# Attention with a mixture of experts: token lists by matmuls of marks, four gather buffers, a new order of the attention's operations, and a quarter of the next expert weights loaded early

### Which function is being tuned?

```python
xn = layernorm(x)                                   # x: (8, 2048, 2048) f32, one sequence per core
# attention: 16 heads of 128, causal
q, k, v = xn @ Wq.T + bq, xn @ Wk.T + bk, xn @ Wv.T + bv
attn = softmax(q @ k.T / sqrt(128), causal) @ v     # per head
a = attn @ Wo.T + bo
# mixture of 8 experts, the best 2 of each token
logits = xn @ router_w + router_b
w, chosen = softmax over the top 2 logits
comb[t] = sum over the chosen e of w[t, e] * silu(xn[t] @ expert_w[e] + expert_b[e])   # expert_w: (8, 2048, 2048)
y = xn + comb @ proj_w + proj_b
f = norm_w * y / sqrt(mean(y * y) + 1e-6)
out = x + a + f
```

### What does the change do?

- The token list is made on the chip. For each of the two choices VectorE marks, for each token tile, the slot's row within its tile (128 columns, f32) and the slot's tile (40 columns with the token's number in its tile, 40 with the tile's number); 32 f32 matmuls of 128x80 add them up in PSUM after the 31st v group, and VectorE makes the list from them. The 32 indirect scatters, the clearing of the list in DRAM and its read are gone. The marks lie in the input buffers `xt`, which are free by then.
- The gather has four buffers in place of two.
- Three windows shrink from 135 to 108 units of schedule, and the four phases grow by as much in sum.
- In phases 0 to 2 the weights of expert 0 for the next phase are loaded when 16 tiles of the phase are done, those of expert 1 when 32 are. In the window only experts 2 to 7 are loaded. The waits of the matmuls on the weights count the three DMAs.
- TensorE issues the scores of step g before the probabilities' transposition of step g - 2, and the second half of that transposition after the values. VectorE takes the row maximum ahead of the other work of a step, and ScalarE the tanh ahead of the second half's copy.
- At the start the third input tile is loaded without a wait, and the statistics of the second and third tiles come behind the normalisation of the tile before. At the end the first combination of expert outputs is made within the last attention steps.

The removal of unused buffers and semaphores and the counts of the new ones are left out here ("...").

```diff
--- before
+++ after
@@ -58,7 +58,10 @@
 NSTEP = NH * NT
 PHASES = NC4
 MOE_MM = ND + 1
-WINDOWS = (70.0, 135.0, 135.0, 135.0, 40.0)
+LAST = [min((e + 1) * NT, (2 * S + 127 * (e + 1)) // 128) for e in range(2)]
+WINDOWS = (70.0, 108.0, 108.0, 108.0, 40.0)
 def step_weight(i):
...
@@ -168,8 +169,8 @@
     cb = sb("cb_s", [128, 512], BF16)
     ident, cmask, ltri, ones = (cb[:, k * 128:(k + 1) * 128] for k in range(4))
-    cf = sb("cf_s", [128, 72], F32)
-    c_w8, c_k, c_s, c_p = cf[:, 0:8], cf[:, 8:24], cf[:, 24:24 + 40], cf[:, 64:65]
+    cf = sb("cf_s", [128, 200], F32)
+    c_w8, c_k, c_s, c_p, c_row = cf[:, 0:8], cf[:, 8:24], cf[:, 24:24 + 40], cf[:, 64:65], cf[:, 72:200]
     cols = sb("cols_s", [128, 3 * NH], F32)
     bqs = sb("bqs", [128, NH], F32)
     epsc = sb("epsc", [128, 1], F32)
...
@@ -216,11 +215,13 @@
     tot, acc, cmp1, cmp2 = rt("tot", 128), rt("acc", 136), rt("cmp1", 128), rt("cmp2", 320)
     te, bse, bs128, eot, eof = rt("te", 8), rt("bse", 9), rt("bs128", 8), rt("eot", 40), rt("eof", 40)
     sf1, sf2 = rt("sf1", NT), rt("sf2", NT)
+    ge, hf1, hf2, rf1, rf2 = rt("ge", NT * 40), rt("hf1", NT), rt("hf2", NT), rt("rf1", NT), rt("rf2", NT)
+    lo = rt("lo", 40)
     es_s = ExitStack()
     wr = [sb(f"wr{i}", [128, ND * 512], BF16, es_s) for i in range(3)]
     gst = [sb(f"gst{i}", [128, 512], BF16, es_s) for i in range(4)]
-    xgr = [sb(f"xgr{i}", [128, D], BF16, es_s) for i in range(2)]
+    xgr = [sb(f"xgr{i}", [128, D], BF16, es_s) for i in range(4)]
     xgst = [sb(f"xgst{i}", [128, D], BF16, es_s) for i in range(2)]
     es_p = ExitStack()
     psT = [ps(f"psT{i}", [128, 1024], BF16, es_p) for i in range(2)]
...
@@ -342,15 +343,12 @@
         q.dma_start(out=xt[0][:], in_=dx[0:128, :]).then_inc(d_x[0], 16)
         q.dma_start(out=cb[:], in_=dcb).then_inc(d_cb, 16)
         q.dma_start(out=xt[1][:], in_=dx[128:256, :]).then_inc(d_x[1], 16)
+        q.dma_start(out=xt[2][:], in_=dx[256:384, :]).then_inc(d_x[2], 16)
         q.dma_start(out=cf[:], in_=dcf).then_inc(d_c, 16)
         q.dma_start(out=cols[:], in_=dcols).then_inc(d_c, 16)
-        q.dma_start(out=tokc[:], in_=dtokc).then_inc(d_c, 16)
         q.dma_start(out=s_rb[:], in_=drb.partition_broadcast(128)).then_inc(d_c, 16)
-        q.wait_ge(v_ms, 3)
-        q.dma_start(out=dtok.rearrange("(p s) o -> p (s o)", p=128), in_=zero[:, 0:NS]).then_inc(d_tz, 16)
-        for t in range(2, 4):
-            q.wait_ge(d_w0[t - 1], 16)
-            q.dma_start(out=xt[t][:], in_=dx[t * 128:(t + 1) * 128, :]).then_inc(d_x[t], 16)
+        q.wait_ge(d_w0[1], 16)
+        q.dma_start(out=xt[3][:], in_=dx[3 * 128:4 * 128, :]).then_inc(d_x[3], 16)
         def group_store(n):
             q.wait_ge(g_sem(n), EVICTED[n])
@@ -464,16 +462,17 @@
             of = dwv[n] if n < NC4 else dwqk[n - NC4]
             q.dma_start(out=wr[n % 3][:], in_=of, max_dma_last_dim=2048).then_inc(d_wr[n % 3], 16)
-        def experts(k):
-            q.dma_start(out=W[k % ND][:], in_=dew[k], max_dma_last_dim=2048).then_inc(d_W[k % ND], 16)
+        def experts(k, lo=0, hi=E):
+            q.dma_start(out=W[k % ND][:, lo * 512:hi * 512], in_=dew[k, :, lo * 512:hi * 512],
+                        max_dma_last_dim=2048 if (hi - lo) % 4 == 0 else 1536).then_inc(d_W[k % ND], 16)
         def gather(s):
-            if s >= 2:
-                q.wait_ge(p_xg, 2 * (s - 1))
-            q.indirect_dma_start(out=xgr[s % 2][:], out_offset=None, in_=dxn[:, :],
+            if s >= 4:
+                q.wait_ge(p_xg, 2 * (s - 3))
+            q.indirect_dma_start(out=xgr[s % 4][:], out_offset=None, in_=dxn[:, :],
                                  in_offset=bass.IndirectOffsetOnAxis(ap=idx[:, s:s + 1], axis=0)
-                                 ).then_inc(d_xgr[s % 2], 16)
+                                 ).then_inc(d_xgr[s % 4], 16)
         q.dma_start(out=s_rw[:], in_=drw).then_inc(d_rw, 16)
         q.wait_ge(d_x[0], 16)
@@ -486,20 +485,10 @@
         weights(2)
         weights(3)
         weights(4)
-        q.wait_ge(d_c, 16 * 4)
-        q.wait_ge(d_tz, 16)
-        q.wait_ge(v_slot, 1)
-        for t in range(NT):
-            for sl in (sl1, sl2):
-                q.indirect_dma_start(out=dtok, out_offset=bass.IndirectOffsetOnAxis(ap=sl[:, t:t + 1], axis=0),
-                                     in_=tokc[:, t:t + 1], in_offset=None).then_inc(s_tok, 16)
         weights(5)
         for r in range(3):
             q.wait_ge(s_xn[r], 16 * ((NT + 2 - r) // 3))
-        q.wait_ge(s_tok, 16 * 2 * NT)
-        q.dma_start(out=idx[:], in_=dtok.rearrange("(s p) o -> p (s o)", p=128),
-                    allow_slow_non_contiguous=True).then_inc(d_idx, 16)
-        q.wait_ge(d_idx, 16)
+        q.wait_ge(v_idx, 1)
         q.wait_ge(v_eo, 1)
         for k in range(8):
             for s in range(5 * k, min(5 * k + 5, NS)):
@@ -527,11 +516,17 @@
             if c:
                 for j in range(ND):
                     q.wait_ge(p_w, (c - 1) * ND + j + 1)
-                    experts(c * ND + j)
-            for k in range(4 * c, 4 * c + 4):
-                q.wait_ge(p_moe, c * NS + 2 + 8 * (k % 4))
-                q.dma_start(out=dpo[k], in_=dpw[k] if k < 8 else dwo[k - 8], max_dma_last_dim=2048).then_inc(d_po, 16)
+                    experts(c * ND + j, 2, E)
+            for k in range(4):
+                q.wait_ge(p_moe, c * NS + 2 + 8 * k)
+                q.dma_start(out=dpo[4 * c + k], in_=dpw[4 * c + k] if c < 2 else dwo[4 * c + k - 8],
+                            max_dma_last_dim=2048).then_inc(d_po, 16)
+                if c + 1 < NC4 and k % 2 == 1:
+                    q.wait_ge(p_moe, c * NS + LAST[k // 2])
+                    for j in range(ND):
+                        experts(c * ND + ND + j, k // 2, k // 2 + 1)
         for r in range(3):
             q.wait_ge(s_y[r], 16 * ((NM + 2 - r) // 3))
@@ -640,6 +635,14 @@
                     q.wait_ge(v_sel, 1)
                     q.matmul(psR[:, 128:256], ltri, msel[:], start=True, stop=True)
                     q.matmul(psR[:, 256:384], ones, msel[:], start=True, stop=True).then_inc(p_rank, 1)
+                if c == 1 and t == 14:
+                    q.wait_ge(v_oh, 1)
+                    for k in range(2):
+                        for u in range(NT):
+                            mm = q.matmul(psR[:, 384:464], xt[k][:, u * 128:(u + 1) * 128],
+                                          xt[2 + k][:, u * 80:(u + 1) * 80], start=k + u == 0,
+                                          stop=k == 1 and u == NT - 1)
+                    mm.then_inc(p_tok, 1)
         for n in range(NV, NG):
             chunk, hl, nk, key = qk_group(n)
             if (n - NV) % 16 == 0:
...
@@ -685,7 +688,7 @@
                     q.wait_ge(d_xgt[m % 3], 16 * (m // 3 + 1))
                     place[m, "x2"] = q.lower_val(place[m] * 2)
                 if s == 0 and j < ND:
-                    q.wait_ge(d_W[j], 16 * (ph + 1))
+                    q.wait_ge(d_W[j], 16 + 48 * ph)
                 if j == ND:
                     if s == 0:
                         q.wait_ge(d_eb[ph % 2], 16 * (ph // 2 + 1))
@@ -759,18 +762,18 @@
         for g in range(NSTEP + 3):
+            if g < NSTEP:
+                scores(g, 0)
             if 2 <= g < NSTEP + 2:
                 probs(g - 2, 0)
-            if g < NSTEP:
-                scores(g, 0)
             moe(MOE[g][0])
+            if g < NSTEP and tgroups(g) == 2:
+                scores(g, 1)
+            if g >= 4 and g % 2 == 0:
+                values((g - 4) // 2)
+            moe(MOE[g][1])
             if 2 <= g < NSTEP + 2 and tgroups(g - 2) == 2:
                 probs(g - 2, 1)
-            if g < NSTEP and tgroups(g) == 2:
-                scores(g, 1)
-            moe(MOE[g][1])
-            if g >= 4 and g % 2 == 0:
-                values((g - 4) // 2)
             moe(MOE[g][2])
...
@@ -845,19 +847,22 @@
         stats(0)
         for t in range(NT):
             b = t % 2
-            if t + 1 < NT:
+            if 2 <= t < NT - 1:
                 stats(t + 1)
             q.wait_ge(a_rs, t + 1)
             q.drain()
             q.tensor_scalar(bmu[:, b:b + 1], mv[:, 2 * b:2 * b + 1], rsig[:, b:b + 1], -1.0, ALU.mult, ALU.mult
                             ).then_inc(v_bmu, 1)
+            if t < 2:
+                stats(t + 1)
             if t:
                 xT_out(t - 1)
             if t >= 2:
                 v_first(t - 2)
         xT_out(NT - 1)
         v_first(NT - 2)
-        q.wait_ge(d_c, 16 * 4)
+        q.wait_ge(d_c, 16 * 3)
         q.tensor_scalar_mul(bqs[:], cols[:, 0:NH], QSCALE)
         v_first(NT - 1)
@@ -928,7 +933,27 @@
         q.drain()
         q.tensor_copy(sl1[:], sf1[:])
         q.tensor_copy(sl2[:], sf2[:])
-        q.drain().then_inc(v_slot, 1)
+        q.tensor_scalar_mul(lo[:], c_s, 128.0)
+        q.drain()
+        for sf, hf, rf in ((sf1, hf1, rf1), (sf2, hf2, rf2)):
```

(90 more changed lines are left out.)

### What does the profiler show before the change?

How to read it: one execution, slowest core, us unless ns; L and a number is a source line. 1 busy time by engine, 2 the same in 40 slices (tenths; PEclk the granted TensorE clock), 3 DMA queues, 4 the chain that set the end, 5 groups by cost and what they waited for, 6 DMA issues and landing times.

```text
span 2738.4 us, 42911 instructions; the slowest of 8 cores (2669.1 to 2738.4 us)
## 1 busy us (share of the span) xinstructions
PE 2327.0 (85%) x13390; PEld 1202.5 (44%) x13390; DVE 1133.5 (41%) x2261; ACT 896.8 (33%) x1719; POOL 427.7 (16%) x277
## 2 busy tenths in 40 slices
PE   4895998999997799756988669995699966999999
PEld 2441444444443454434544334453344533444444
DVE  4520011111112554565535665446654453544443
ACT  3410111111112544555434554445544441101010
POOL 0013011111101000200002000011000004655653
PEclk9997999999997799867999669997699978999999
DMA  8952467677666768795676974759947585454542
GB/s 221 251 98 37 85 136 174 154 171 171 163 167 132 123 164 204 157 170 95 165 182 153 172 130 124 196 161 179 148 120 188 144 297 166 164 188 147 181 152 92
DMA packets 284194, 433.05 MB, mean 158 GB/s; under 512 B 50736, under 2 KB 232656, under 8 KB 273744
## 3 DMA queue, kind: packets, MB, share of 16 engines
q0 software_dynamic: 120832, 164.74, 34.8%
q1 hardware_dynamic: 144720, 257.17, 30.3%
q10 hardware_dynamic: 18432, 8.40, 1.2%
HBM read 432.89 MB, written 116.43 MB: 201 GB/s over the span
## 4 chain that ended last, share of the span: by engine, by line
PE 64%; DMA 11%; issue 8%; DVEq 7%; DVE 6%; ACT 3%; ACTq 0%; POOL 0%; POOLq 0%; SPq 0%
PE psM L698 13%; PE psG L649 12%; PE psE L818 8%; PE psG L618 8%; PE psE L805 8%; DMA xgr<-xn_rows,idx 5%; PE psP L738 5%; PE psO L755 4%; PE psS L721 3%; DMA xgt<-xg 3%; DVEq L984 2%; DVE nmax L970 2%; DVEq L974 2%; DVEq L991 2%; PE psT L594 2%
## 5 line engine op out<-in xcount | busy, mean ns | idle before, releaser
L698 PE MATMUL psM<-W,xgt 128*128 x2496 | 600.7, 382 | 22.6 <-DMA xgt<-xg 16.7
L649 PE MATMUL psG<-xnT,wr 128*128 128x512 bf16 x2048 | 455.3, 383 | 0.0
L1163 ACT ACTIVATE pr<-psS,nmax 128x1024 bf16<-128x1024 f32 (+7 forms) x384 | 329.9, 859 | 364.8 <-DVE nmax L970 356.5
L738 PE MATMUL psP<-cb_s,pr 128*128 128x128 bf16 x2176 | 214.6, 242 | 245.1 <-DVE pr L985 100.0
L698 PEld LDWEIGHTS psM<-W,xgt 128*128 128x128 bf16 x2496 | 239.2, 98 | 292.0 <-issue 41.5
L970 DVE TENSOR_REDUCE nmax<-psS 128x1 f32<-128x1024 f32 (+7 forms) x256 | 252.4, 986 | 211.6 <-PE psS L725 158.9
L738 PEld LDWEIGHTS psP<-cb_s,pr 128*128 128x128 bf16 x2176 | 161.1, 108 | 360.3 <-issue 327.0
L649 PEld LDWEIGHTS psG<-xnT,wr 128*128 128x128 bf16 x2048 | 200.8, 99 | 237.4 <-issue 8.9
L618 PE MATMUL psG<-wr,xnT 128*128 128x512 bf16 x1024 | 240.3, 395 | 32.7 <-issue 32.7
L1005 DVE SCALAR_TENSOR_TENSOR ys<-th,psM 128x512 bf16<-128x512 f32 x156 | 107.2, 687 | 301.8 <-ACT th L1150 274.8
L818 PE MATMUL psE<-W,cat_s 128*128 128x512 bf16 x1024 | 227.4, 381 | 1.5 <-DMA cat_s<-cat 1.5
(11 more groups left out here) (127 smaller groups left out, 2088.2 us busy)
## 6 DMA issues: line engine op xcount, KB each, us to landing
xgt<-xg SPq DMA_DIRECT2D x156, 512.0 KB, 4.7
W<-ew POOLq DMA_DIRECT2D x64, 1024.0 KB, 51.4
xg<-xgst SPq DMA_DIRECT2D x39, 512.0 KB
y<-ys SPq DMA_DIRECT2D x156, 128.0 KB, 4.9
xt<-x SPq DMA_DIRECT2D x16, 1024.0 KB, 9.5
wr<-wqk POOLq DMA_DIRECT2D x8, 2048.0 KB, 24.4
qk<-gst SPq DMA_DIRECT2D x128, 128.0 KB
W<-po SPq DMA_DIRECT2D x16, 1024.0 KB, 30.2
```

The source lines that it names most:

```text
L649: mm = q.matmul(psG[n % 5][:, :], wr[chunk % 3][:, j * 512 + hl * 128:j * 512 + (hl + 1) * 128], xnT[:, j * S + nk * 512:j * S + (nk + 1) ...
L698: mm = q.matmul(psM[m % 2][:, :], xgt[m % 3][:, j * 128:(j + 1) * 128], W[j][:, bass.ds(place[m], 512)], start=j == 0, stop=False)
L738: mm = q.transpose(psP[:, u * 128:(u + 1) * 128], pr[g % 3][:, (8 * k + u) * 128:(8 * k + u + 1) * 128], ident)
L1163: q.activation(pr[g % 3][:, lo:hi], psS[:, o:o + hi - lo], AF.Exp, bias=nmax[:, 2 * b + half:2 * b + half + 1], accum_out=rsum[:, 2 * b + ...
```

### What were the times without the change?

| | value |
|---|---|
| time, median of 3 runs | 2852.62 us (2743.87 to 2979.82) |
| profiled execution, its own time | 2739.94 us |
| its span on the slowest core | 2738.4 us (all cores: 2669.1 to 2738.4) |
| TensorE matmuls busy | 2327.0 us (85%) |
| VectorE busy | 1133.5 us (41%) |
| ScalarE busy | 896.8 us (33%) |
| GpSimd busy | 427.7 us (16%) |
| DMA moved | 433.05 MB, mean 158 GB/s |
| mean granted TensorE clock, slowest core | 0.907 of full speed |

### What happened to the run time?

Run time went down by 4.8%.

| | before | after |
|---|---|---|
| time, median | 2798.24 us (4 runs, 2715.02 to 2979.82) | 2600.11 us (4 runs, 2595.12 to 2745.56) |
| ratio (of which executions: see below) | 1 | 0.952, 95% interval 0.9392 to 0.9648 |
| profiled execution's own time | 2739.94 us | 2595.64 us |
| span, slowest core (all cores) | 2738.4 us (2669.1 to 2738.4) | 2594.1 us (2564.7 to 2594.1) |
| TensorE matmuls busy | 2327.0 us (85%) | 2282.4 us (88%) |

The kernel is faster by 4.8%. I compare the profiled executions part by part.

A forecast was written before the change was run, and what follows sets the result against it. TensorE was taken to bound the kernel except in the windows between expert phases, where the attention step's loop does. Terms summed to 113 us off the profiled 2740 us, giving 2627 us, moved to 2680 us for higher timed runs; range 2600 to 2785 us.

The forecast's parts named there:

- order of work: Attention step: scores issued ahead of TensorE's wait for the probabilities (170 us in all) fill part of it, gaining 20 us.
- the gathers: Gathered rows (xgr), waits of 23.6 us: four buffers and the earlier token list should remove 15 us.
- the shorter windows with the early loads: Three windows between expert phases: 28 us leave each, moved steps cost 13 us per phase; 36 us gained after crowding.
- the token list: Between 200 and 275 us, scatters queued: matmuls need some 35 us, not 75; new f32 matmuls cost 12; net gain 25 us.
- the start: Start of the kernel: of 48.8 us of waits for xn, 8 us are taken back.
- the end: End of the kernel: of 26.1 us of waits for comb, 9 us are taken back.
- crowding: Windows and phases: a deduction of 9 us in all from the gain of 15 us per window, leaving 36 us.
- this collision: Phases: early loads collide with tile loads and output stores, TensorE waits; 2900 us if the new order is slower too.
- The level: Whole kernel: 2627 us from the profiled execution, 2634 to 2740 us from the higher timed runs; likeliest put at 2680 us.

### Why was the prediction right, and which of its terms were not?

The forecast was a faster kernel, likeliest at 2680 us within 2600 to 2785 us; it took 2600.11 us, at the very edge of the range. The sum of the terms was 113 us; the median core gained 137 us and the slowest 144 us. The direction was right, the sizes were not, and that the sum came so close is in part luck. The order of work was worth 65 us more than forecast and the gathers 19 us more; the shorter windows with the early loads were worth 36 us less, the token list and the start together 15 us less, and the end 7 us less.

**Main cause: the order of work within an attention step, 85 us of 137.** With the old order put back on all three engines, and everything else of the change left in, the median span was 2666.6 us against 2581.5 us, and the attention with its expert tiles took 1340.7 us, as before the change (1336.2 us). The prediction gave this term 20 us, reasoning that scores issued ahead of a wait fill part of it. That counted TensorE's idle time only. The step is a loop through three engines (scores, maximum, exponential, scaling, transposition, copy), and in the windows no engine is full: before, TensorE was busy 30.39 of 50 us, VectorE 35.62, ScalarE 29.75. In such a loop the wait is the symptom; what sets the pace is which operation stands ahead of the scores on TensorE and ahead of the maximum on VectorE. Moving both forward took TensorE's waits for the probabilities from 244 to 67 us and ScalarE's for the maximum from 356 to 112 us over the whole span, while a wait of the scores for an earlier exponential rose from nothing to 73 us. The groups of the transposition and of the exponential (line, operation, count, busy us and mean ns, idle us before them and what ended most of it), each before and after:

```profile
L738 PE MATMUL psP<-cb_s,pr 128*128 128x128 bf16 x2176 | 214.6, 242 | 245.1 <-DVE pr L985 100.0
...
L741 PE MATMUL psP<-cb_s,pr 128*128 128x128 bf16 x2176 | 203.6, 234 | 68.9 <-ACT pt L1216 25.3
...
L1163 ACT ACTIVATE pr<-psS,nmax 128x1024 bf16<-128x1024 f32 (+7 forms) x384 | 329.9, 859 | 364.8 <-DVE nmax L970 356.5
...
L1199 ACT ACTIVATE pr<-psS,nmax 128x1024 bf16<-128x1024 f32 (+7 forms) x384 | 330.6, 861 | 113.4 <-DVE nmax L1002 112.2
```

**The two halves of that order belong together.** With both halves old the median span was 2666.6 us. With the old order on TensorE alone the median span was 2737.6 us, 156 us above the changed kernel; with the old order on VectorE and ScalarE alone 2645.4 us, 64 us above. In the first, the maximum on VectorE waits for scores that stand behind a transposition, and the copy that frees the next transposition waits behind the maximum: 170.8 us of TensorE's waiting.

**The windows: forecast 36 us, measured nothing.** The prediction took 28 us off each of three windows (84 us), charged the phases 13 us each (39 us) for the attention steps moved into them, and 9 us in all for crowding. With neither early loads nor shorter windows the kernel had windows of 425.7 us and phases of 747.2 us in sum, and a median span of 2574.1 us; with both, 345.9 and 836.3 us, and 2581.5 us. So 80 us left the windows and 89 us came to the phases.

The term that failed is the crowding. With the windows shortened but no early loads, the phases took 793.3 us: the moved steps cost them 46 us, near the 39 us forecast. The early loads cost them the other 43 us, 15 us in each of the three phases that carry them and nothing in the fourth. The prediction had named this collision, but only as its way to a slower kernel; in the sum it stood at 9 us. (It also took a window for 140 us long; they lasted 157 to 165 us before.)

- What the early loads cost is mostly waits for expert tiles: 63 us in the median over the cores, 25 us without the early loads. The early loads are batches of 16 DMAs behind tile 16 and tile 32, and TensorE stands still soon after, as the next tile's load on the sync queue lands late. On core 1 of the changed kernel the first batch was issued from 938 us and had landed by 975 us. Meanwhile the sync queue's issue of a tile load lasted 9.50 us where the one before took 0.32 us. It landed 24 us after its issue (5.0 us is the median of all), and TensorE waited 15.03 us for it:

```profile
942.06 0.32 SPq L402 DMA_DIRECT2D xgt<-xg  x1
...
943.12 0.75 SPq L366 DMA_DIRECT2D qt<-qk  x1
943.91 1.89 SPq L367 DMA_DIRECT2D kt<-qk  x1
945.85 0.94 SPq L368 DMA_DIRECT2D vt<-v  x1
946.88 9.50 SPq L402 DMA_DIRECT2D xgt<-xg  x1
```

```profile
970.82 4.85 PE L701 MATMUL psM<-W,xgt 128*128 x11 [15.03 <-DMA xgt<-xg]
```

  The early batch is only a part of this wait. The tile's load stands directly behind the loads of the next head's q, k and v on the same queue, and without the early loads the load at the same place still took 19.9 us to land and TensorE waited 11.7 us. After the wait the matmuls come at half clock: the granted clock was 1.00 from 940 to 955 us, TensorE then stood idle for 15 us, and in the 4.85 us behind that it was 0.50 (1.2 GHz; 11 matmuls, where eight had taken 1.89 us before). So the wait costs more than its length. On that core the wait for expert tiles was 66.7 us in all, 33.5 us with the early loads taken out and the short windows kept, and 18.6 us with the long windows as well. The Trainium skill, in "DMA: Bandwidth & Descriptors", section "Queues, rings and completion order", says that each DMA engine takes turns between the queues it has work for, a packet at a time; the trace agrees in so far as a load on the sync queue took 24 us and not 5.0 while a batch on the GpSimd queue was under way. That the turn-taking is the mechanism is not shown here, and the 19.9 us without the batch show that it is not the whole of it.
- What the early loads save is the other side. A full load of a window's weights took 127 us from its first issue to its last landing (core 1), so without early loads the short windows came out at 125 us each and not at 115, with 26.5 us of waits for the weights in all. Against the 43 us in the phases this is no gain: three executions without the early loads had median spans of 2565.1 to 2579.1 us, three of the changed kernel 2573.3 to 2581.5 us, which is within their scatter.

**The gathers: forecast 15 us, measured 34.** The q/k groups took 510.8 us before and 476.6 us after in the median. The same 476.6 us came with four buffers and the old, late token list, so by elimination it is the buffers and not the earlier list; a kernel with two buffers and the new list was not run. The forecast took only part of the 23.6 us of waits for gathered rows; the clock was the rest. In this stretch the granted clock was 0.98 on core 1 before and 1.00 after, and TensorE's busy time fell from 487.7 to 477 us for the same 2674 matmuls.

**Token list and start: forecast 25 + 8 us, measured 18 together in the median.** This is read at the start of the q/k groups. Putting the scatters back cost the median core 8 us up to there and nothing that can be measured in its whole span (2577.6 against 2581.5 us), and 14 us in the time of the slowest. The forecast read the stall off the slowest core and gave it to all: in the trace before, the waits for "issue" in the v groups were 19.5 to 32.7 us on cores 0 to 3 and under 0.5 us on cores 4 to 7. The marks cost 7.27 us of TensorE, not 12:

```profile
181.38 7.27 PE L642 MATMUL psR<-xt 128*128 128x80 f32 x64
```

The remaining 9 us are the start by elimination, which agrees with the term of 8; no run undid the start alone.

**The end: forecast 9 us, measured 2.** The wait for the first combination fell from 20.0 to 14.9 us at its longest, and a wait of 10.3 us for the attention's output (cat_s) took its place.

**The level.** The prediction had 2627 us from the profiled execution and then moved to 2680 us because the timed runs of before lay higher. The timed runs after gave 2595 to 2605 us: the profiled execution was the right base.

### What carries over to other kernels?

Where no engine of a pipelined loop is full, look at what stands ahead of the operation that starts the next turn of the loop, on every engine, and move it forward on all of them in one edit. Of the two halves of this reordering, the one on VectorE and ScalarE alone was 71 us worse than none, the one on TensorE alone 21 us better, and both together 85 us better. Moving work out of a window in which no engine is full has two prices: what the work costs where it goes (here 46 us, near the forecast), and what the transfers that move with it do to the loads already there (43 us, forecast 9). When a change bundles several parts, run the kernel without each of them: here the early loads and the shorter windows gained nothing, and their absence would have been as good.

### What did the runs show of the hardware?

- 32 indirect scatters, each with 128 pieces of four bytes, slowed TensorE's own instruction stream on cores 0 to 3: one matmul each 2.9 us (3.4 us in the trace before), with no semaphore behind the wait. Cores 4 to 7 ran the same program without it. In the trace before, core 0 ran 109 matmuls between 195 and 255 us and core 4 253. The cause of the difference between the cores was not tried. The Trainium skill, in "DMA: Bandwidth & Descriptors", section "Specifications", gives 512 bytes as the least size of a transfer at line rate. In that stretch core 0 moved 51 GB/s at a DMA share of 0.50 and core 4 61 GB/s at 1.10, where an expert phase moved 177 GB/s at 0.71, which agrees. It does not explain the stall, as core 4 lost nothing, and core 1, which stalled, had a DMA share of only 0.15 between 212 and 240 us.
- An f32 matmul of 128x80 appeared as two records: 64 for the 32 of the program, 7.27 us in all, so 0.11 us each from start to start.
